# Graph layer on one core: output tile with four pair slots in place of two, and a semaphore for each

## The chip, the cores and the metric

The kernel runs on one core of a Trainium2 chip. The metric is device time in microseconds (us), the median over runs of the whole program. Engines are named as the profile names them: PE (matrix engine), PEld (its weight loads), DVE (vector), ACT (scalar), POOL (GpSimd), SP (sync). ACT, SP and POOL also issue DMA transfers; an issue is shown as ACTq, SPq or POOLq.

## The reference

`x` has 100,000 nodes of 128 float32 features; there are 25,000 edges, sorted by `dst`, each with a 128-wide attribute.

```python
h = maximum(layernorm(x), 0)
msg = relu(h[src] + edge_attr)
agg = segment_sum(msg, dst, num_segments=100000)
y = (1 + eps) * h + agg
out = x + relu(y @ W1 + b1) @ W2 + b2
```

## The kernel before

The nodes are cut into 196 blocks of 512 (four nodes in each of 128 partitions). Two blocks make a pair. Each pair has three windows of 128 edges, whose source rows are gathered from `x` in DRAM by indirect DMA (POOL, L422).

Every engine runs the same software pipeline, written as a list of steps, one per block. At step s an engine works on block s minus the lag of the stage. Within a step the order is the order of the code. The sequence of 24 steps (U = 24, the number of slots of `x_t`) is a loop body: steps 0 to 23 are written out, then a hardware loop (`Fori`) runs the body six times (steps 24 to 167), and the rest is written out to the end. So each engine jumps back to the start of the body five times, ahead of steps 48, 72, 96, 120 and 144. Four blocks make a batch, for which the scale factors of the layer norm are computed together. The stages, with their lags:

- POOL: gather the edge rows `xs_t` (0, L422), normalise them to `z_t` (6, L436, after the batch's factors).
- DVE: statistics of the block (0, L487) and of the gathered rows (0, L573). Then `add` (14, L674), which writes `o_t` from `ps_o` plus `x_t`. In the first step after a batch come the factors: `rstd` (L589, L595) and `nbias` (L599, lag 1 from the batch's last block). In odd steps come the selection matrices `sel` (6, L658), in even steps `m_lo` (7, L628) and the edge sum in `z_t` (5, L621).
- ACT: in even steps first `store` of a pair of `o_t` (18, L798) and then `load_x` (L313) of the pair that takes the freed `x_t` slots. After these come `copy_h`, `ps_h` to `hT` (11, L832), in each batch's last step the square root `std` (0, L807), the normalised block `h_t` (5, L819), `bias_relu`, `ps_u` to `uT` (12, L837), and in odd steps `m_hi` (6, L827).
- PE: four transposes and the edge matmuls into `ps_h` (10, L928 and L936), `up` with W1 into `ps_u` (11, L943), `down` with W2 into `ps_o` (13, L950 and L954). `ps_h`, `ps_u` and `ps_o` have two buffers each.
- SP: loads `pair_t` (0) and `ea_t` (4) with the edge starts, L336, twelve pair slots each.

`o_t` holds four blocks, so two pairs. At an even step s, `add` on DVE writes block s - 14 into the slot of block s - 18, and `store` on ACT at that same step s sends blocks s - 18 and s - 17 off. Before it writes, `add` waits until the last store of that slot has landed (`stored[k]`). `load_x` for a pair follows its `store` in the same step, on the same queue, and has no wait of its own.

The last two blocks overlap, so the last pair is stored with two DMAs (L793, L795), and ACT waits for all stores at the end. A second path, for edges that aren't sorted evenly, isn't run with these inputs.

Of the kernel before, what the change touches and what calls it, by code (L numbers as in the profile page):

```python
# [7 lines left out]
D = 128  # L8
# [3 lines left out]
TILES = 4  # L12
BLOCK = 128 * TILES
N_BLOCKS = -(-NODES // BLOCK)
# [4 lines left out]
N_PAIRS = N_BLOCKS // 2  # L19
# [17 lines left out]
U = 24  # L37
UP = U // 2
H_SLOTS = 12
Z_SLOTS = 6  # L40
M_SLOTS = 4

GE = 125
G_ROUNDS = EDGES // GE
# [32 lines left out]
def gnn_layer(nc, x, pairs, dst_flat, edge_attr, w1, b1, w2, b2, eps, out):  # L77
# [8 lines left out]
    fp32 = mybir.dt.float32  # L86
# [11 lines left out]
    with ctx:  # L98
        def sb(name, shape, dt):
            return ctx.enter_context(nc.sbuf_tensor(name, shape, dt))  # L100
# [4 lines left out]
        def sem(name):  # L105
            return ctx.enter_context(nc.semaphore(name))
# [7 lines left out]
        z_t = sb("z_t", [128, Z_SLOTS, WINS, D], fp32)  # L114
        m_hi = sb("m_hi", [128, M_SLOTS, WINS, D], fp32r)
        m_lo = sb("m_lo", [128, M_SLOTS, WINS, D], fp32r)
        sel = sb("sel", [128, M_SLOTS, WINS, TILES, WP], fp32r)
        rel = sb("rel", [128, UP, WINS], fp32)
        hT = sb("hT", [128, 4, BLOCK], fp32)
        uT = sb("uT", [128, 4, BLOCK], fp32)  # L120
        o_t = sb("o_t", [128, 4, TILES, D], fp32)
        NN = BATCH * TILES
        NS = NN + BATCH // 2 * WINS
        stats = sb("stats", [128, U // BATCH, NS, 3], fp32)
# [65 lines left out]
        pair_loaded = [sem(f"pair_loaded{i}") for i in range(UP)]  # L190
        ea_loaded = [sem(f"ea_loaded{i}") for i in range(UP)]
        xs_gathered = [[sem(f"xs_gathered{i}_{k}") for k in range(2)] for i in range(UP)]
        stored = [sem(f"stored{i}") for i in range(2)]
        stats_ready = sem("stats_ready")
        std_ready = sem("std_ready")
        rstd_ready = sem("rstd_ready")
# [48 lines left out]
        def ordinary(eng):  # L245


            eng.wait_ge(s_flag, 1)
            return eng.value_load(flag[0:1, 0:1], min_val=0, max_val=3)

        def pipeline(eng, step, lag):


            for c in range(U):
                step(0, c)
            with eng.Fori(1, ROUNDS) as i:
                for c in range(U):
                    step(i, c)
            for n in range(ROUNDS * U, N_BLOCKS + lag):
                step(n // U, n % U)  # L260
# [10 lines left out]
        def pair_no(i, c):  # L271

            return i * UP + c // 2

        def b2_by_dve(i, c):
            return isinstance(i, int) and i * U + c >= N_BLOCKS - B2_BY_DVE
# [7 lines left out]
        def no(i, c):  # L284

            return i * U + c
# [14 lines left out]
        def at_least(eng, sem, value):  # L301

            if not isinstance(value, int) or value > 0:
                eng.wait_ge(sem, value)
# [165 lines left out]
        def _(dve):  # L470
# [153 lines left out]
            def edge_low(i, c):  # L624

                s = c // 2 % M_SLOTS
                dve.wait_ge(hi_ready, pair_no(i, c) + 1)
# [24 lines left out]
            def select(i, c):  # L652
                p, s = c // 2, c // 2 % M_SLOTS
                dve.wait_ge(rel_ready, i * (U // BATCH) + c // BATCH + 1)
                at_least(dve, psh_ready, 2 * (pair_no(i, c) - M_SLOTS + 1))
                for w in range(WINS):
                    n = CUTS[w + 1] - CUTS[w]
                    last = ve.tensor_scalar(sel[:, s, w, :, 0:n], offs[:, :, 0:n], rel[:, p, w:w + 1], None, ALU.is_equal)  # L658
                last.then_inc(sel_ready, 1)
# [6 lines left out]

            def add(i, c):

                s = c % 4
                dve.wait_ge(pso_ready, no(i, c) + 1)  # L670
                at_least(dve, stored[s // 2], 16 * (i * (U // 4) + c // 4))
                if b2_by_dve(i, c):
                    dve.wait_ge(xb_ready, no(i, c) + 1 - (N_BLOCKS - B2_BY_DVE))
                ve.tensor_tensor(o_t[:, s, :, :].rearrange("p j f -> p (j f)"), ps_o[c % 2][:],  # L674
                                 x_t[:, c, :, :].rearrange("p j f -> p (j f)"), ALU.add).then_inc(o_ready, 1)

            def step(i, c):
                run(rows_stats, i, c)
                run(add, i, c, ADD_LAG)
                batch_ended = c % BATCH == 0  # L680
                if batch_ended:
                    run(move_base, i, c, 1)
                    run(reciprocals, i, c, 1)
                if b2_by_dve(i, c - B2_LAG):
                    run(add_b2, i, c, B2_LAG)
                if (c - SELECT_LAG) % 2 == 1:
                    run(select, i, c, SELECT_LAG)
                if batch_ended:
                    run(node_factor, i, c, 1)
                if (c - LOW_LAG) % 2 == 1:  # L690
                    run(edge_low, i, c, LOW_LAG)
                if batch_ended:
                    run(offsets, i, c, 1)
                if (c - SUM_LAG) % 2 == 1:
                    run(edge_sum, i, c, SUM_LAG)
                if isinstance(i, int) and by_dve(i, c - DVE_EDGES_LAG):
                    run(early_edges, i, c, DVE_EDGES_LAG)
                if batch_ended:
                    run(relative, i, c, 1)
# [85 lines left out]
        def _(act):  # L785
# [1 line left out]


            def store(i, c):
                k = c % 4 // 2  # L790
                act.wait_ge(o_ready, no(i, c) + 2)
                if isinstance(i, int) and no(i, c) == LAST - 1:
                    act.dma_start(out[(LAST - 1) * BLOCK:LAST * BLOCK, :].rearrange("(p j) f -> p (j f)", j=TILES),  # L793
                                  o_t[:, 2 * k, :, :].rearrange("p j f -> p (j f)")).then_inc(stored[k], 16)
                    act.dma_start(out[LAST * BLOCK:NODES, :].rearrange("(p j) f -> p (j f)", j=TILES),  # L795
                                  o_t[LAST_P0:128, 2 * k + 1, :, :].rearrange("p j f -> p (j f)")).then_inc(stored[k], 16)
                else:
                    act.dma_start(out[bass.ds(no(i, c) * BLOCK, 2 * BLOCK), :].rearrange("(b p j) f -> p b (j f)", b=2, j=TILES),  # L798
                                  o_t[:, 2 * k:2 * k + 2, :, :].rearrange("p b j f -> p b (j f)")).then_inc(stored[k], 16)
# [59 lines left out]
            def step(i, c):  # L859
                if isinstance(i, int) and i == 0 and c % 2 == 0 and X_EARLY + c < U:  # L860
                    load_x(act, 0, X_EARLY + c)
                if (c - STORE_LAG) % 2 == 0:
                    run(store, i, c, STORE_LAG)

                    if not (isinstance(i, int) and i * U + c < STORE_LAG):
                        run(lambda i, c: load_x(act, i, c), i, c, STORE_LAG - U)
                run(copy_h, i, c, COPY_LAG)
                if c % BATCH == BATCH - 1:
                    run(deviations, i, c)
                if isinstance(i, int) and i == 0:  # L870
                    for k in EARLY_NORM["step"].get(c, ()):
                        normalise(0, k)
                if not is_early(i, c - NORM_LAG):
                    run(normalise, i, c, NORM_LAG)
                run(bias_relu, i, c, RELU_LAG)
                if (c - HIGH_LAG) % 2 == 1:
                    run(edge_high, i, c, HIGH_LAG)
# [18 lines left out]
            with act.If(ordinary(act) == 0):  # L896
                pipeline(act, step, STORE_LAG)

                act.wait_ge(stored[0], 16 * (N_BLOCKS // 4))
                act.wait_ge(stored[1], 16 * (N_BLOCKS // 4 + 1))  # L900
            with act.Else():
                in_any_order()

# [117 lines left out]
```

## Time and profile before

| | |
|---|---|
| median of 3 runs | 688.24 us (687.89 to 689.78) |
| profiled execution | 687.85 us |
| its span, first to last instruction | 686.1 us |
| mean granted PE clock | 0.981 of full speed |
| DMA traffic | 142.38 MB, mean 208 GB/s |
| busy: PE, DVE, ACT, POOL | 597.4, 568.8, 574.5, 450.1 us |

"Busy" is the time in which an engine executes. Where the profile shows an idle stretch of an engine, it names in square brackets its length and what ended it (the releaser). "issue" stands for time in which no wait shows. A granted clock of 1.00 is 2.4 GHz, one of 0.50 is 1.2 GHz. The profiled execution lies 0.39 us below the median, and 1.75 us lie around its span.

### The profile page before, as it was taken

To read this page: it belongs to the slowest core of one execution; us is meant where nothing else is said; L and a number is where in the kernel's file an instruction comes from. 1 tells how busy PE (TensorE), PEld (TensorE's weight loads), DVE (VectorE), ACT (ScalarE), POOL (GpSimd) and SP (SyncE) were. 2 spreads that over 40 slices of the span, in tenths; PEclk is the share of its full clock that TensorE was granted. 3 is DMA by queue.
4 is the path that set the end of the run, shared out by engine and by line. 5 is a ranking of instruction groups with operands and counts; after the bars stand their busy time and mean duration, and the time that the engine had idled before them with its cause. 6 is when DMAs were issued, how large, how long until landed. Compare 5 with 4: busy or idle time off the path is not lost.

```text
span 686.1 us, 16325 instructions
## 1 busy us (share of the span) xinstructions
PE 597.4 (87%) x3661; PEld 472.9 (69%) x3723; DVE 568.8 (83%) x1489; ACT 574.5 (84%) x1330; POOL 450.1 (66%) x596
## 2 busy tenths in 40 slices
PE   1059999897999989998899979999799999899997
PEld 0048777676777767776777767777677777777785
DVE  6579898897888968898799879899789989889884
ACT  0976998996889878988898978998799899899992
POOL 1768767766776757677577666867567767667420
PEclk9999999998999989999999999999999999999999
DMA  6575777776777766786777757777577678665323
GB/s 202 156 193 138 225 242 228 222 230 200 226 219 219 247 181 207 232 239 189 221 223 216 247 180 235 228 232 226 172 249 237 209 234 249 213 216 176 107 94 143
DMA packets 148369, 142.38 MB, mean 208 GB/s; under 512 B 55375, under 2 KB 93516, under 8 KB 148308
## 3 DMA queue, kind: packets, MB, share of 16 engines
q10 hardware_dynamic: 52338, 99.64, 43.6%
q1 hardware_dynamic: 86562, 22.85, 14.6%
q0 software_dynamic: 9408, 19.29, 9.5%
q14 instruction: 49, 0.40, 0.2%
q8 instruction: 12, 0.20, 0.1%
HBM read 90.51 MB, written 51.20 MB: 207 GB/s over the span
## 4 chain that ended last, share of the span: by engine, by line
DVE 27%; DMA 17%; issue 17%; PE 15%; ACT 13%; ACTq 4%; SPq 3%; POOL 3%; DVEq 1%; POOLq 0%
DMA out<-o_t 15%; DVE stats L487 7%; ACT h_t L819 6%; PE ps_u L943 5%; PE ps_o L954 5%; DVE o_t L674 4%; DVE sel L658 4%; DVE z_t L621 3%; DVE m_lo L628 3%; ACT hT L832 3%; ACT uT L837 2%; DVE stats L573 2%; PE ps_h L936 2%; PE ps_h L928 2%; SPq L336 2%
## 5 line engine op out<-in xcount | busy, mean ns | idle before, releaser
L422 POOL DMA_INDIRECT xs_t<-in_x,pair_t x294 | 286.7, 975 | 84.8 <-issue 67.0
L819 ACT ACTIVATE h_t<-x_t,nbias,rstd 128x128 f32<-128x128 f32 x784 | 320.8, 485 | 2.5 <-DVE nbias L599 1.5
L954 PEld LDWEIGHTS ps_o<-w_sb,uT 128*128 128x128 f32 x1568 | 209.3, 194 | 72.7 <-issue 66.9
L943 PE MATMUL ps_u<-hT,w_sb 128*128 128x512 f32 x392 | 211.5, 622 | 41.7 <-ACT hT L832 41.6
L436 POOL TENSOR_SCALAR z_t<-xs_t,rstd,nbias 128x128 f32<-128x128 f32 x282 | 160.4, 572 | 120.8 <-DVE nbias L599 91.7
L954 PE MATMUL ps_o<-w_sb,uT 128*128 128x128 f32 x1568 | 209.7, 278 | 3.3
L674 DVE TENSOR_TENSOR o_t<-ps_o,x_t 128x512 f32<-128x512 f32 x196 | 133.1, 679 | 91.0 <-DMA out<-o_t 78.0
L487 DVE BATCH_NORM_STATS2 stats<-x_t 128x6 f32<-128x256 f32 x392 | 146.9, 417 | 0.0
L928 PE MATMUL ps_h<-ident,h_t 128*128 128x128 f32 x784 | 120.3, 277 | 19.9 <-issue 19.9
L936 PE MATMUL ps_h<-sel,m_hi 128*128 128x344 f32 (+1 forms) x392 | 126.4, 336 | 10.2 <-DVE m_lo L628 10.2
L832 ACT ACTIVATE hT<-ps_h 128x512 f32<-128x512 f32 x196 | 114.9, 586 | 23.7 <-issue 13.3
L837 ACT ACTIVATE uT<-ps_u,b_sb 128x512 f32<-128x512 f32 x196 | 132.1, 674 | 2.7 <-PE ps_u L943 2.7
L658 DVE TENSOR_SCALAR sel<-offs,rel 128x344 fp32r<-128x344 f32 (+1 forms) x294 | 128.0, 489 | 0.0
L936 PE MATMUL ps_h<-sel,m_lo 128*128 128x344 f32 (+1 forms) x392 | 109.9, 300 | 0.0
L928 PEld LDWEIGHTS ps_h<-ident,h_t 128*128 128x128 f32 x784 | 94.5, 144 | 22.0 <-issue 22.0
L943 PEld LDWEIGHTS ps_u<-hT,w_sb 128*128 128x128 f32 x392 | 64.5, 193 | 48.5 <-ACT hT L832 28.9
L936 PEld LDWEIGHTS ps_h<-sel,m_hi 128*128 128x128 f32 x392 | 75.9, 194 | 10.5 <-issue 10.5
L936 PEld LDWEIGHTS ps_h<-sel,m_lo 128*128 128x128 f32 x392 | 76.3, 195 | 0.0
L573 DVE BATCH_NORM_STATS2 stats<-xs_t 128x6 f32<-128x256 f32 x147 | 60.9, 414 | 12.7 <-DMA xs_t<-in_x,pair_t 11.6
L807 ACT ACTIVATE std<-stats,lneps 128x22 f32<-128x22 f32 (+1 forms) x49 | 15.8, 323 | 57.0 <-DVE stats L573 47.5
L628 DVE SCALAR_TENSOR_TENSOR m_lo<-z_t,m_hi 128x384 fp32r<-128x384 f32 x98 | 55.8, 570 | 1.7 <-ACT m_hi L827 1.7
L621 DVE SCALAR_TENSOR_TENSOR z_t<-z_t,ea_t 128x384 f32<-128x384 f32 x98 | 54.1, 552 | 0.0
(68 smaller groups left out, 191.4 us busy)
## 6 DMA issues: line engine op xcount, KB each, us to landing
out<-o_t ACTq DMA_DIRECT2D x97, 512.0 KB
x_t<-in_x ACTq DMA_DIRECT2D x91, 512.0 KB, 5.4
ea_t<-in_edge_attr SPq DMA_DIRECT2D x294, 64.0 KB, 2.7
pair_t<-in_pairs SPq DMA_DIRECT2D x294, 1.0 KB
xs_t<-in_x,pair_t POOLq DMA_INDIRECT x294, 4.5
x_t<-in_x SPq DMA_DIRECT2D x6, 512.0 KB, 8.5
x_t<-in_x ACTq DMA_DIRECT2D x2, 256.0 KB, 4.1
out<-o_t ACTq DMA_DIRECT2D x1, 256.0 KB
```

Of the source, the lines that this page charges most:

```text
L422: pool.indirect_dma_start(out=xs_t[:, p, w, :], out_offset=None, in_=x, in_offset=bass.IndirectOffsetOnAxis(ap=pair_t[:, p, w, 0:1], axis= ...
L436: last = nc.gpsimd.tensor_scalar(z_t[:, p % Z_SLOTS, w, :], xs_t[:, p, w, :], rstd[:, k, q:q + 1], nbias[:, k, q:q + 1], ALU.mult, ALU.add)
L487: last = ve.bn_stats(stats[:, k, o + j:o + j + 2, :].rearrange("p a b -> p (a b)"), x_t[:, c, j:j + 2, :].rearrange("p j f -> p f j"))
L658: last = ve.tensor_scalar(sel[:, s, w, :, 0:n], offs[:, :, 0:n], rel[:, p, w:w + 1], None, ALU.is_equal)
L674: ve.tensor_tensor(o_t[:, s, :, :].rearrange("p j f -> p (j f)"), ps_o[c % 2][:], x_t[:, c, :, :].rearrange("p j f -> p (j f)"), ALU.add). ...
L819: last = sc.activation(h_t[:, c % H_SLOTS, j, :], x_t[:, c, j, :], ACT.Relu, bias=nbias[:, k, o + j:o + j + 1], scale=rstd[:, k, o + j:o + ...
L832: sc.activation(hT[:, c % 4, :], ps_h[c % 2][:], ACT.Copy).then_inc(hT_ready, 1)
L837: sc.activation(uT[:, c % 4, :], ps_u[c % 2][:], ACT.Relu, bias=b1_sb[:]).then_inc(uT_ready, 1)
L928: te.matmul(ps[:, 128 * j:128 * j + 128], h_t[:, c % H_SLOTS, j, :], ident[:], is_transpose=True, start=(j == 0), stop=False, skip_group_c ...
L936: last = te.matmul(o, part[:, s, w, :], sel[:, s, w, :, first - CUTS[w]:end - CUTS[w]], start=False, stop=(w == pieces[-1][0] and part is ...
L943: te.matmul(ps_u[c % 2][:], w1_sb[:], hT[:, c % 4, :], start=True, stop=True).then_inc(psu_ready, 1)
L954: last = te.matmul(ps[:, 128 * j:128 * j + 128], uT[:, c % 4, 128 * j:128 * j + 128], w2_sb[:], start=(j == 0 and not with_b2), stop=(j == ...
```

## The change

`o_t` gets eight blocks (four pairs) in place of four, 8 KB more in each partition. The four pair slots have one semaphore each. `add` writes block c to slot c mod 8 and waits for the store of four pairs before, and `store` reads from the same slots. At the end ACT waits for four semaphores in place of two. Lags and orders are the same.

```diff
+O_SLOTS = 4
...
-        o_t = sb("o_t", [128, 4, TILES, D], fp32)
+        o_t = sb("o_t", [128, 2 * O_SLOTS, TILES, D], fp32)
...
-        stored = [sem(f"stored{i}") for i in range(2)]
+        stored = [sem(f"stored{i}") for i in range(O_SLOTS)]
...
             def add(i, c):
 
-                s = c % 4
+                s = c % (2 * O_SLOTS)
                 dve.wait_ge(pso_ready, no(i, c) + 1)
-                at_least(dve, stored[s // 2], 16 * (i * (U // 4) + c // 4))
+                at_least(dve, stored[s // 2], 16 * (i * (UP // O_SLOTS) + c // 2 // O_SLOTS))
...
             def store(i, c):
-                k = c % 4 // 2
+                k = c // 2 % O_SLOTS
...
-                act.wait_ge(stored[0], 16 * (N_BLOCKS // 4))
-                act.wait_ge(stored[1], 16 * (N_BLOCKS // 4 + 1))
+                for k in range(O_SLOTS):
+                    uses = (N_PAIRS - k + O_SLOTS - 1) // O_SLOTS
+                    act.wait_ge(stored[k], 16 * (uses + (k == (N_PAIRS - 1) % O_SLOTS)))
```

## Rows read from the trace of the kernel before

**Rows 1.** The page: the chain that ended last, by line.

```profile
DMA out<-o_t 15%; DVE stats L487 7%; ACT h_t L819 6%; PE ps_u L943 5%; PE ps_o L954 5%; DVE o_t L674 4%; DVE sel L658 4%; DVE z_t L621 3%; DVE m_lo L628 3%; ACT hT L832 3%; ACT uT L837 2%; DVE stats L573 2%; PE ps_h L936 2%; PE ps_h L928 2%; SPq L336 2%
```

**Rows 2.** Waits, 71 to 650.1 us: total, times, longest.

```profile
DVE o_t L674 <- DMA out<-o_t: 75.6, 49, 4.6
...
ACT std L807 <- DVE stats L573: 41.1, 36, 2.1
PE ps_u L943 <- ACT hT L832: 41.1, 39, 3.8
```

**Rows 3.** `up` on PE: its count from 71 to 650.1 us (two per block), then the timeline.

```profile
L943 PE MATMUL ps_u<-hT,w_sb x352: 590/592/1217, 71.5 to 647.5; 128*128 128x512 f32 x176
...
71.46 1.13 PE L943 MATMUL ps_u<-hT,w_sb 128*128 128x512 f32 x2 [0.45 <-ACT hT L832]
...
165.44 2.07 PE L943 MATMUL ps_u<-hT,w_sb 128*128 128x512 f32 x2 [3.84 <-ACT hT L832]
...
346.99 1.05 PE L943 MATMUL ps_u<-hT,w_sb 128*128 128x512 f32 x2
...
485.76 2.07 PE L943 MATMUL ps_u<-hT,w_sb 128*128 128x512 f32 x2 [3.39 <-ACT hT L832]
...
650.65 1.13 PE L943 MATMUL ps_u<-hT,w_sb 128*128 128x512 f32 x2 [0.55 <-ACT hT L832]
```

**Rows 4.** Windows: length, busy (count) of PE, PEld, DVE, ACT, POOL; PE clock, DMA share, GB/s.

```profile
335.18:346.99 11.81, 11.76 (x78) 9.42 (x78) 10.37 (x29) 9.99 (x24) 8.19 (x12) 1.00 0.65 194
...
165.44:171.28 5.84, 5.84 (x20) 4.53 (x21) 4.50 (x14) 5.09 (x12) 2.64 (x4) 0.50 0.72 224
...
407.12:411.65 4.53, 4.53 (x19) 3.21 (x20) 3.67 (x11) 4.42 (x11) 1.63 (x3) 0.66 0.39 137
...
600.99:604.04 3.05, 3.05 (x20) 2.45 (x21) 2.55 (x9) 3.05 (x8) 1.38 (x3) 1.00 0.79 261
```

**Rows 5.** ACT's timeline over one batch: start, us, instruction, idle before it.

```profile
337.65 0.32 ACT L807 ACTIVATE std<-stats,lneps 128x22 f32<-128x22 f32 x1 [1.67 <-DVE stats L573]
...
338.24 0.39 ACTq L798 DMA_DIRECT2D out<-o_t  x1
...
363.03 0.33 ACT L807 ACTIVATE std<-stats,lneps 128x22 f32<-128x22 f32 x1 [0.97 <-DVE stats L573]
...
375.55 0.32 ACT L807 ACTIVATE std<-stats,lneps 128x22 f32<-128x22 f32 x1 [1.00 <-DVE stats L573]
```

**Rows 6.** DVE's timeline over the same batch.

```profile
341.69 0.69 DVE L674 TENSOR_TENSOR o_t<-ps_o,x_t 128x512 f32<-128x512 f32 x1 [1.40 <-DMA out<-o_t]
...
343.31 0.18 DVE L599 SCALAR_TENSOR_TENSOR nbias<-stats,rstd 128x22 f32<-128x22 f32 x1
...
349.84 0.41 DVE L573 BATCH_NORM_STATS2 stats<-xs_t 128x6 f32<-128x256 f32 x1
...
354.51 0.69 DVE L674 TENSOR_TENSOR o_t<-ps_o,x_t 128x512 f32<-128x512 f32 x1 [1.50 <-DMA out<-o_t]
```

**Rows 7.** ACT around its jump to step 48, and the same `hT` at step 120.

```profile
161.89 0.51 ACT L827 ACTIVATE m_hi<-z_t 128x384 fp32r<-128x384 f32 x1
162.80 0.39 ACTq L798 DMA_DIRECT2D out<-o_t  x1
...
164.71 0.60 ACT L832 ACTIVATE hT<-ps_h 128x512 f32<-128x512 f32 x1 [2.31 <-issue]
...
406.39 0.60 ACT L832 ACTIVATE hT<-ps_h 128x512 f32<-128x512 f32 x1 [2.76 <-issue]
```

**Rows 8.** POOL's last gather of a batch; gathers' landing times, 330 to 360 and 180 to 240 us.

```profile
347.97 0.94 POOL L422 DMA_INDIRECT xs_t<-in_x,pair_t  x1 [0.30 <-issue]
...
DMA to landing us min/median/max: 2.7/4.6/4.9
...
DMA to landing us min/median/max: 2.7/4.7/5.7
```

**Rows 9.** DVE's last `add` instructions.

```profile
681.32 1.29 DVE L674 TENSOR_TENSOR o_t<-ps_o,x_t 128x512 f32<-128x512 f32 x2 [1.33 <-DMA out<-o_t]
```

## The prediction, written before the changed kernel was run

> **What bounds the kernel now.** I read the page's chain first. Its largest item is the store of `o_t`, 15% of the span [rows 1], which is unusual for a transfer that nothing reads afterwards. The waits tell who pays: DVE's `add` waits 75.6 us in 49 pieces for a store to land, nearly once for each of the 49 batches. Behind it ACT's `std` waits 41.1 us for DVE's statistics, and PE's `up` waits 41.1 us for ACT's `hT` [rows 2]. So one wait seems to travel from DVE over ACT to PE, and it must not be added up three times.
>
> The timelines show the loop it closes [rows 5, 6]. ACT's `std` starts at 337.65, when DVE's statistics are ready. ACT's queue issues the store 0.59 us later, at 338.24. DVE has been waiting for that store since 340.29 and starts `add` at 341.69, 3.45 us after the issue. From there DVE works without a break to the statistics of the batch's last block, whose last instruction ends at 349.84 + 0.41 = 350.25, 8.56 us after `add` began. Then ACT's next `std` can start, and the next store lands for the `add` of 354.51. The loop is 0.59 + 3.45 + 8.56 and 0.03 of hand-over, 12.6 us for four blocks; the two `std` at 363.03 and 375.55 stand 12.52 apart [rows 5].
>
> Now what each engine would need alone for four blocks:
> - PE: where it waits for nothing, `up` starts at 335.18 and four blocks later at 346.99, 11.81 us with 11.76 busy [rows 3, 4]. In this window and elsewhere the spacings of blocks alternate between 2.91 and 2.98, so a batch is 2 x (2.91 + 2.98) = 11.78 us.
> - ACT: 375.55 - 363.03 - 1.00 of waiting = 11.52 us [rows 5]. Over the undisturbed batches this lies between 11.5 and 11.8; I use 11.6.
> - DVE: 354.51 - 341.69 - 1.50 = 11.32 us [rows 6].
>
> PE is the slowest of the three, by 0.2 us over ACT, but the loop through the store is slower than all of them.
>
> **The account of the span that can change.** From the `up` at 71.46 to that at 650.65 there are 579.2 us and 352 / 2 = 176 blocks, 44 batches [rows 3], 13.16 us each. At 11.78 they would take 518.3. The 60.9 us between have two parts:
> - The five jumps of the loop body. At each, ACT stands idle 2.31 to 2.76 us (mean 2.56) before `hT`, with no wait showing and with the store issued late: 162.80 is after the start of `m_hi` at 161.89, where a normal batch has it 0.59 after `std` [rows 5, 7]. PE then waits 3.84 at the first and 3.39 at the last, 17.4 in the five, and its clock drops to 1.2 GHz: the next block takes 5.84 us at a granted clock of 0.50, or 4.53 where it is 0.66 on average [rows 3, 4]. The five blocks take 25.3 in place of 5 x 2.95 = 14.8, so 10.5 more. Together 27.9 us.
> - The rest, 60.9 - 27.9 = 33.0 us, is the loop through the store: some 0.8 us a batch, partly PE's short waits, partly the somewhat longer blocks behind each (3.05 with the clock at 1.00 [rows 4]).
>
> **The change part by part.**
> *Four slots, four semaphores.* `add` at step s now waits for the store that ACT issued at step s - 4, some 11.8 us before, against 3.45 us from issue to release [rows 5, 6]. Even at a jump, where the issue is late by 2 to 3 us, 5 us are left. The 75.6 us of DVE's waiting go to nearly zero. What PE gets of it is what counts: the 33.0 us go, since the next limit is PE's own 11.78.
>
> *The jumps.* The idle time of ACT before `hT` is ACT's own; the change has no part in it, and I leave it at 2.56. What changes is the margin ahead of it. PE needs `hT` one step after its transposes, a step being 2.95 us and `hT` 0.6, so ACT can slip by at most 2.3 us. It can't keep all of that, because `std` waits for statistics which DVE makes late: behind the `add` of the step before come `m_lo`, the edge sum and the statistics, which I read as 2.7 us, and `std` has at most 3.9 us from there (2.95 of the step and the 0.95 of PE's transposes and edge matmuls). That leaves 1.1 to 1.2. Between jumps ACT regains 6 x (11.78 - 11.6) = 1.1 us. So 2.56 - 1.1 = 1.4 us reach PE at each jump. PE has waited that long elsewhere (1.60 before 600.99) and the block after was 3.05 us at clock 1.00 [rows 4], so I take 0.25 for the block after and no drop of the clock: 5 x 1.7 = 8.3 us remain of 27.9. Bounds: 0, if the margin holds all of it, and 27.9, if all stays.
>
> *The next loop: gathers.* DVE's `nbias` (end 343.49) lets POOL go on, whose gather for the first block of the next batch is issued at 347.97, 4.48 later; it lands 4.6 after the issue (median), then come 0.41 of statistics, and `nbias` ends 1.80 after `add` begins (343.49 - 341.69) [rows 6, 8]. That is 11.29 us a batch, 0.5 under PE's. In the stretch from 180 to 240 the longest landing is 5.7 us [rows 8], which makes 12.4. So single batches will wait, and with 93% or more of ACT's and PE's time taken little is made up again. No row has the landing times at the faster pace, in which the same traffic passes in 7% less time. I take 2.5 us in all, near the low end, since the two medians of 4.6 and 4.7 leave room; bounds 0 and 0.6 us a batch.
>
> *End and start.* The last two `add` wait 1.33 us for a store [rows 9]; with four slots that store isn't theirs, so 1.3 us go. The two more end waits on ACT are for stores that landed long before: nothing. The register work for `add`'s threshold is the same count. Each is hidden behind the last store, and would cost well under 0.1 us if it weren't. Before 71.46 there is hardly a wait: nothing.
>
> Sum: 33.0 + 27.9 - 8.3 - 2.5 + 1.3 = 51.4 us. The profiled execution took 687.85, 0.39 under the median, so 636.4; I say 636. ACT alone gives a check: 44 x 11.6 + 5 x 2.56 = 523.2 against 579.2 is 56 us less, so nothing much under 631 unless ACT itself gets shorter.
>
> **The rivals.**
> - *PE isn't the bound, ACT is throughout.* PE's 11.76 busy of 11.81 would include time in which matmuls only wait in its pipeline. Then a batch is ACT's 11.6: 687.85 - 56.0 - 1.3 = 630.5. For it: `hT` is ready only some 0.1 us before some of the `up`. Against: the spacings of 2.91 and 2.98 stay the same where ACT has half a us to spare. The Trainium skill, Perfetto Trace Analysis, section Identifying the Most-Contended Engine, says that TensorE's matmul busy share is no good measure of how near the engine is to its limit, and points to weight-load time; that is 9.42 of 11.81 here [rows 4], so by that rule PE would have room. Chance 0.05.
> - *The gathers' loop takes over.* At landings of 5.6 to 5.7 us a batch is 12.3 to 12.4: 44 x 12.35 = 543.4, with the ACT idle at the jumps now in the shadow or adding up to 8 us. The result is 650 to 660, say 655. For it: 5.7 occurred, and traffic gets denser. Against: the medians of 4.6 and 4.7 [rows 8]. Chance 0.12.
> - *The jumps cost what they cost.* If ACT has no margin (its waits for the statistics eat it all), PE waits over 3 us again and its clock falls. 27.9 in place of 8.3: 656; half of it, 646. Against: ACT's idle time is at most 2.76 [rows 7], and today's 3.4 to 3.8 includes a debt from the store loop. Chance 0.09.
> - *Nothing changes.* The `add` wait would be DVE's spare time and PE's waits for `hT` would come from ACT's own load: 688. Against: ACT itself waits on DVE in every batch [rows 2, 5]. Chance 0.02.
> - *Slower.* Without the brake of the stores, stores, loads and gathers crowd together and the gather lands later. The place is DVE's statistics of `xs_t` waiting on the gather, once a batch. It decides from a batch of 13.2 us less 0.6 for the jumps, 12.6, so from a landing of 12.6 - 6.7 = 5.9 us as the median. At 6.2 the batch is 12.9: 44 x 0.3 = 13 us more, 701. Chance 0.03.
>
> **How the numbers follow.** The forecast's own case has 0.69 and reaches from 629 (jumps and gathers at 0 would be 687.85 - 33.0 - 27.9 - 1.3 = 625.7, but ACT's floor cuts it at about 630) to 645. With the ACT case, half of the jump case and part of the gathers' case, 629 to 653 leaves out under 2 in 10. A measurement of this kernel can tell about 0.3%, 2 us, from no change. Faster: 0.69 + 0.05 + 0.12 + 0.09 = 0.95; same 0.02; slower 0.03.
>
> **What would show it.** In the profile after: `add` has no releaser "DMA out<-o_t", except in single places; `std` stands 11.7 to 11.9 us apart in place of 12.6; the distance from the `up` of the same block as at 71.46 to that as at 650.65 is near 530; five waits of PE for `hT` of 1 to 2 us remain, and the granted clock shows no drops in mid-span. DVE's waiting moves to `ps_o` (PE), 0.1 to 0.5 us a step, since it now has work of 11.3 in 11.8. If waits on `xs_t` grow beyond 10 us in all, the gathers' case holds. If the clock falls five times again, the jumps' case holds. The prediction is wrong if ACT's batch gets longer than 11.8 by itself, or if PE's free batch isn't 11.78.

## The result, and the profile after

The changed kernel takes 653.88 us (median of 4 runs, 652.18 to 655.64) against 688.76 us for the kernel before in the same runs: a ratio of 0.949, 95% interval 0.946 to 0.952. It is 35 us faster. The forecast was 636 with a range of 629 to 653: the direction is right, the size too large by half, and the time just outside the range.

The profiled execution took 652.18 us, the fastest of the four, with a span of 650.4. Its page, chain by line, against [rows 1]:

```profile
PE ps_o L956 22%; PE ps_u L945 21%; PE ps_h L938 12%; PE ps_h L930 10%; PE ps_o L952 5%; DMA xs_t<-in_x,pair_t 4%; ACT h_t L820 4%; DVE stats L488 2%; DVE sel L659 1%; ACT hT L833 1%; POOL z_t L437 1%; DVE o_t L675 1%; ACTq L314 1%; DVE m_lo L629 1%; ACT m_hi L828 1%
```

The store is gone from the chain, and PE's lines make up 70% of it. The waits (total, times, longest), here over the whole span, where the kernel before has 78.0 us for the store, 47.5 for `std` and 41.6 for `hT` (the [rows 2] are for 71 to 650.1 us):

```profile
DVE o_t L675 <- PE ps_o L956: 41.7, 71, 4.9
...
ACT std L808 <- DVE stats L574: 27.0, 31, 3.4
...
DVE stats L574 <- DMA xs_t<-in_x,pair_t: 16.9, 19, 2.6
...
PE ps_u L945 <- ACT hT L833: 15.3, 8, 3.1
...
ACT hT L833 <- issue: 12.9, 5, 2.9
```

No wait for a store is left. DVE now waits for PE. PE still waits for `hT`, but in 8 pieces in place of 40. The timeline of `up` shows where they are; the block of 72.32 is that of 71.46 before, and 615.61 that of 650.65 [rows 3]:

```profile
72.32 1.13 PE L945 MATMUL ps_u<-hT,w_sb 128*128 128x512 f32 x2 [1.81 <-ACT hT L833]
...
158.56 1.12 PE L945 MATMUL ps_u<-hT,w_sb 128*128 128x512 f32 x2 [2.87 <-ACT hT L833]
163.20 1.05 PE L945 MATMUL ps_u<-hT,w_sb 128*128 128x512 f32 x2
...
303.70 1.02 PE L945 MATMUL ps_u<-hT,w_sb 128*128 128x512 f32 x2
309.88 1.97 PE L945 MATMUL ps_u<-hT,w_sb 128*128 128x512 f32 x2 [3.11 <-ACT hT L833]
314.59 1.02 PE L945 MATMUL ps_u<-hT,w_sb 128*128 128x512 f32 x2
...
615.61 1.12 PE L945 MATMUL ps_u<-hT,w_sb 128*128 128x512 f32 x2
```

The 44 batches take 615.61 - 72.32 = 543.3 us in place of 579.2. PE's own pace makes 518.3 of it, so 25.0 us are left of 60.9. Of these the five jumps hold 21.6: the waits are 2.87, 2.37, 3.11, 2.08 and 2.49 (12.9), and the blocks behind them take 4.64 to 4.71 in place of 2.95 (8.7 more). The windows of two such blocks show why, as in [rows 4]: a granted clock of 0.64 on average (before, 0.50 and 0.66 in the two of [rows 4]), between the levels of 1.2 and 2.4 GHz.

```profile
309.88:314.59 4.71, 4.71 (x19) 3.40 (x20) 0.77 (x2) 4.71 (x12) 4.00 (x7) 0.64 0.90 275
158.56:163.20 4.64, 4.64 (x20) 4.04 (x21) 1.62 (x4) 4.64 (x12) 4.02 (x6) 0.64 0.97 285
```

The rest of the 44 batches misses PE's pace by only 3.4 us. So the loop through the store was cut as forecast, and the jumps kept most of their price. ACT's timeline around the jump to step 96, against [rows 7]:

```profile
302.10 0.60 ACT L833 ACTIVATE hT<-ps_h 128x512 f32<-128x512 f32 x1
303.38 0.33 ACT L808 ACTIVATE std<-stats,lneps 128x22 f32<-128x22 f32 x1 [0.68 <-issue]
303.61 1.63 ACT L820 ACTIVATE h_t<-x_t,nbias,rstd 128x128 f32<-128x128 f32 x4
305.15 0.67 ACT L838 ACTIVATE uT<-ps_u,b_sb 128x512 f32<-128x512 f32 x1
305.72 0.51 ACT L828 ACTIVATE m_hi<-z_t 128x384 fp32r<-128x384 f32 x1
306.83 0.39 ACTq L799 DMA_DIRECT2D out<-o_t  x1
307.41 0.44 ACTq L314 DMA_DIRECT2D x_t<-in_x  x1
309.16 0.60 ACT L833 ACTIVATE hT<-ps_h 128x512 f32<-128x512 f32 x1 [2.93 <-issue]
```

`hT` is due by about 306.0 (the next `up` would start at 303.70 + 2.91 = 306.6). From `std` to `hT` it takes 5.78 us, of which 3.45 pass before the store is issued; in a usual batch the store follows `std` by 0.59 [rows 5].

### The profile page after: what moved, and what is told of

Its sections match the earlier page's. It is cut to its first block, busy times and chain, and to the rows that moved or that the text cites. A ratio compares the mean times of both kernels' runs of the same rounds, so it can differ in the third digit from the quotient of the medians.

```text
span 650.4 us, 16385 instructions
## 1 busy us (share of the span) xinstructions
PE 591.6 (91%) x3723; PEld 469.6 (72%) x3723; DVE 566.7 (87%) x1489; ACT 571.6 (88%) x1330; POOL 453.3 (70%) x596
## 4 chain that ended last, share of the span: by engine, by line
PE 70%; DVE 9%; ACT 7%; DMA 5%; issue 5%; ACTq 2%; POOL 2%; DVEq 0%; SPq 0%; POOLq 0%
PE ps_o L956 22%; PE ps_u L945 21%; PE ps_h L938 12%; PE ps_h L930 10%; PE ps_o L952 5%; DMA xs_t<-in_x,pair_t 4%; ACT h_t L820 4%; DVE stats L488 2%; DVE sel L659 1%; ACT hT L833 1%; POOL z_t L437 1%; DVE o_t L675 1%; ACTq L314 1%; DVE m_lo L629 1%; ACT m_hi L828 1%
## 5 line engine op out<-in xcount | busy, mean ns | idle before, releaser
L945 PE MATMUL ps_u<-hT,w_sb 128*128 128x512 f32 x392 | 207.5, 611 | 15.6 <-ACT hT L833 15.3
L437 POOL TENSOR_SCALAR z_t<-xs_t,rstd,nbias 128x128 f32<-128x128 f32 x282 | 162.8, 581 | 82.0 <-DVE nbias L600 60.9
L675 DVE TENSOR_TENSOR o_t<-ps_o,x_t 128x512 f32<-128x512 f32 x196 | 134.8, 688 | 51.4 <-PE ps_o L956 41.7
L833 ACT ACTIVATE hT<-ps_h 128x512 f32<-128x512 f32 x196 | 115.6, 590 | 21.0 <-issue 12.9
L659 DVE TENSOR_SCALAR sel<-offs,rel 128x344 fp32r<-128x344 f32 (+1 forms) x294 | 116.4, 450 | 0.0
L938 PEld LDWEIGHTS ps_h<-sel,m_hi 128*128 128x128 f32 x392 | 75.5, 193 | 10.6 <-issue 10.6
L574 DVE BATCH_NORM_STATS2 stats<-xs_t 128x6 f32<-128x256 f32 x147 | 61.1, 416 | 18.6 <-DMA xs_t<-in_x,pair_t 16.9
L952 PE MATMUL ps_o<-b_rows,b_ones 128*128 128x512 bf16 x184 | 70.7, 384 | 0.0
L629 DVE SCALAR_TENSOR_TENSOR m_lo<-z_t,m_hi 128x384 fp32r<-128x384 f32 x98 | 58.2, 594 | 1.7 <-ACT m_hi L828 1.7
```

The costliest lines, as they stand in the source:

```text
L437: last = nc.gpsimd.tensor_scalar(z_t[:, p % Z_SLOTS, w, :], xs_t[:, p, w, :], rstd[:, k, q:q + 1], nbias[:, k, q:q + 1], ALU.mult, ALU.add)
L833: sc.activation(hT[:, c % 4, :], ps_h[c % 2][:], ACT.Copy).then_inc(hT_ready, 1)
L938: last = te.matmul(o, part[:, s, w, :], sel[:, s, w, :, first - CUTS[w]:end - CUTS[w]], start=False, stop=(w == pieces[-1][0] and part is ...
L945: te.matmul(ps_u[c % 2][:], w1_sb[:], hT[:, c % 4, :], start=True, stop=True).then_inc(psu_ready, 1)
```

## The experiments

The ratios are to the kernel before in the same runs, with 95% intervals. "Over PE's pace" is the time from the `up` at about 71 us to the one 176 blocks later, less 518.3, in the profiled execution; "PE waits" are its waits for `hT` within it (behind the first of the two `up`), and "drops" the falls of the granted clock within it. e1 and e3 have one more drop at its very start, in the block of the first `up`, behind a gather that came late; its cost (1.7 and 1.6 us) is in their "over PE's pace". The last three columns are of one execution each, while the median is of four or more.

| kernel | median us | ratio (interval) | over PE's pace | PE waits | drops |
|---|---|---|---|---|---|
| before | 688.76 | 1 | 60.9 | 41.2 | 5 |
| the change | 653.88 | 0.949 (0.946 to 0.952) | 25.0 | 13.5 | 5 |
| e1 three slots | 652.47 | 0.952 (0.949 to 0.955) | 22.9 | 12.3 | 4 |
| e2 two slots, store lag 16 | 648.56 | 0.944 (0.941 to 0.947) | 22.6 | 13.2 | 5 |
| e3 no jump | 633.43 | 0.923 (0.919 to 0.926) | 6.0 | 1.8 | 0 |
| e4 copy_h first | 640.88 | 0.934 (0.932 to 0.937) | 14.0 | 11.1 | 0 |
| e5 room only | 687.92 | 1.001 (0.998 to 1.003) | 63.1 | 41.9 | 5 |
| e6 two slots, no jump | 672.61 | 0.979 (0.975 to 0.983) | 45.0 | 34.0 | 0 |
| e7 e3 and e4 | 633.13 | 0.920 (0.916 to 0.924) | 9.4 | 6.2 | 1 |
| e8 e7 and store lag 16 | 631.56 | 0.918 (0.914 to 0.922) | 6.6 | 5.5 | 0 |
| e9 jump in mid-batch | 632.98 | 0.921 (0.916 to 0.925) | 6.2 | 3.2 | 0 |
| e10 two jumps | 647.43 | 0.941 (0.936 to 0.946) | 19.8 | 7.7 | 2 |
| e11 std last | 644.87 | 0.938 (0.933 to 0.944) | 16.3 | 10.6 | 3 |
| e12 e9 and e11 | 625.75 | 0.908 (0.906 to 0.911) | 0.6 | 0.3 | 0 |

**What the slots are for: e1, e2 and e5.**

```diff
-O_SLOTS = 4
+O_SLOTS = 3
```

> Three pair slots in place of four. Theory (a loop through the store was cut): add at step s then waits for the store issued two steps before, some 5.9 us, against 3.45 us from issue to release, so the wait is gone in steady state and shows only where ACT's store issue is late at a jump of the loop body. Expected: within 1 us of the kernel with four slots (653 to 655 us), add waits for stores under 5 us in all. Rival (the depth matters in proportion, as stores take turns with other traffic): halfway, 660 to 672 us, with add waiting 20 us or more.

652.5 us: three slots do what four do, and no wait of `add` for a store shows in the profile, at the jumps either.

The next edit is made on the kernel before, with its two slots:

```diff
-STORE_LAG = 18
+STORE_LAG = 16
```

> The kernel before (two slots) with the stores two steps earlier (lag 16 in place of 18). Theory: what counts is the distance between the store's issue and the add that takes its slot, not the number of slots; the distance becomes two steps, 5.9 us against 3.45, so the same gain as three slots, 653 to 657 us. Rival: ACT's queue is now held by the store's wait for add (one step before), and ACT, with under 2% of spare time, loses what DVE gains: 670 us or more, with new waits of ACT on o_t.

Two slots with an earlier store do it too, and no wait for a store shows. Distance in steps is what counts, by either way. ACT wasn't held by the stores: no wait of ACT for `add` shows, and its `hT` idles 15.2 us in all for "issue", against 12.9. That e2 is 0.8% faster than e1 wasn't forecast, and it took 648.6 where 653 to 657 were expected. Their 44 batches are alike (22.6 and 22.9 over PE's pace); of the 1.65 us between the two profiled executions 1.3 lie ahead of them, where e1 has the late gather. The rest of the 3.9 us between the medians isn't explained, and e8 against e7 (0.918 and 0.920, intervals overlapping) doesn't show such a gain.

And this one too:

```diff
-        o_t = sb("o_t", [128, 4, TILES, D], fp32)
+        o_t = sb("o_t", [128, 8, TILES, D], fp32)
```

> The kernel before with o_t of eight blocks of which only the first four are used: the memory of the change without its slots, so that everything behind o_t lies 8 KB further. Theory: where the tiles lie has no effect, same as the kernel before within 0.3%. Rival (part of the gain or loss comes from where the tiles lie): a difference of 0.5% or more.

The room alone, and the moved tiles behind it, do nothing.

**Are the jumps the 21.6 us: e3, e6 and e10.** In e3 the loop is taken out, with `ROUNDS` set to 1, so that the last line writes out every step.

```diff
             for c in range(U):
                 step(0, c)
-            with eng.Fori(1, ROUNDS) as i:
-                for c in range(U):
-                    step(i, c)
             for n in range(ROUNDS * U, N_BLOCKS + lag):
```

> Four slots, and the 196 steps written out with no hardware loop, so no jump (addresses become constants too). Theory: 21.6 of the 25.0 us by which the changed kernel misses PE's own pace of 11.78 us a batch lie at the five jumps (12.9 us of PE waiting for hT and 8.7 us of half clock). Expected: 654 - 21.6 = 632 us, 630 to 635, one stretch of full clock, ACT's idle before hT of 2.2 to 2.9 us gone. Rival (the jumps only uncover a shortage that ACT, at 11.6 of 11.78 us a batch, or the gathers have anyway, and the loss comes back elsewhere): 642 us or more.

633.4 us, the ratio 0.923, in the range that was expected. By the ratios that is 18 us off, and in the profiles 19.0 us (25.0 to 6.0), a little less than the 21.6 of the jumps. `hT`'s idle for "issue" is gone but for 0.4 us. In the same stretch of ACT, where the jump to step 48 was, the store follows `std` by 0.63 us and `hT` by 2.75:

```profile
154.60 0.32 ACT L805 ACTIVATE std<-stats,lneps 128x22 f32<-128x22 f32 x1 [1.42 <-DVE stats L571]
155.23 0.43 ACTq L796 DMA_DIRECT2D out<-o_t  x1
155.69 0.49 ACTq L311 DMA_DIRECT2D x_t<-in_x  x1
157.35 0.58 ACT L830 ACTIVATE hT<-ps_h 128x512 f32<-128x512 f32 x1
```

The same edit on the kernel before (two slots):

> The kernel before (two slots) with all steps written out, no jump. Theory: two separate losses, the loop through the store (12.6 us a batch) and the jumps. Without jumps the 44 batches take 44 x 12.6 = 554 in place of 579 us, so 25 us less than before: 660 to 665 us, with add still waiting about 1.4 us for a store once a batch, 60 us or more in all. The four slots are then worth 28 to 32 us against the kernel with four slots and no jump. Rival (the jump sets off the waits for stores, which fade without it): 640 to 650 us.

672.6 us, not 660 to 665. `add` waits for stores as expected (61.3 us), and quiet batches take 12.4, but others take up to 14.7 and the mean is 563.2 / 44 = 12.8.

```profile
DVE o_t L671 <- DMA out<-o_t: 61.3, 57, 2.0
ACT std L804 <- DVE stats L570: 58.2, 44, 3.2
...
PE ps_u L940 <- ACT hT L829: 35.0, 45, 2.7
```

So the loop through the store alone costs 45.0 - 6.0 = 39 us, where the forecast gave it 33.0, and the jumps alone 25.0 - 6.0 = 19. That is 58 and 6.0 of neither, 64 against the 60.9 of both: the two losses nearly add up. Part of the batches' waiting may have been hidden by the jumps, but single executions of one of these kernels lie up to 3.7 us apart, so the 3 us don't show it.

```diff
-            with eng.Fori(1, ROUNDS) as i:
-                for c in range(U):
-                    step(i, c)
+            with eng.Fori(0, (ROUNDS - 1) // 2) as m:
+                for r in range(2):
+                    for c in range(U):
+                        step(m * 2 + (r + 1), c)
```

> Four slots, the loop body twice as long (48 steps), so two jumps in place of five. Theory: the loss goes with the number of jumps, 21.6 / 5 = 4.3 us each: 654 - 3 x 4.3 = 641 us, 639 to 643, with two waits of 2 to 3 us and two drops of the clock. Rival (the gain without a loop comes from something else in the written-out code, constant addresses and thresholds, which this kernel doesn't have): about 652 us, with the loss between jumps grown.

647.4 us, between the two. With 48 steps in the body each jump is dearer. PE itself now stands still there, 1.15 and 1.46 us before its transposes with no wait showing, before it waits for `hT`; the jump and the slow block behind it cost (7.38 + 5.82 + 6.18 + 4.70 - 4 x 2.95) / 2 = 6.1 us each. The change's jumps, taken the same way from the spacings of `up`, cost 4.5. The stretches between lost 7.5 us in place of 2.7. The median is over the 639 to 643 that were expected, and why the stretches lost more is open. So "the loss goes with the number of jumps" holds only in direction.

```profile
226.57 1.05 PE L957 MATMUL ps_o<-w_sb,uT 128*128 128x128 f32 x8
228.78 0.66 PE L931 MATMUL ps_h<-ident,h_t 128*128 128x128 f32 x4 [1.15 <-issue]
...
232.88 2.07 PE L946 MATMUL ps_u<-hT,w_sb 128*128 128x512 f32 x2 [2.94 <-ACT hT L834]
```

**Why a jump reaches PE in full: e4, e9 and e11.**

```diff
             def step(i, c):
...
+                run(copy_h, i, c, COPY_LAG)
                 if (c - STORE_LAG) % 2 == 0:
                     run(store, i, c, STORE_LAG)
...
-                run(copy_h, i, c, COPY_LAG)
```

> Four slots; in ACT's even steps copy_h stands ahead of store and load_x. Theory: at a jump hT waits for the jump itself and then for the issue of two DMAs that stand ahead of it in the queue (about 1.2 to 2 us of the 2.2 to 2.9 us idle time). With hT first, ACT's idle time before hT at a jump falls to about 1 to 1.5 us, PE's wait to about 1 us, and the clock doesn't drop: 654 - 5 x (1.3 + 1.7) = about 639 us, 636 to 644. Rival (nearly all of the delay is the jump and its instruction fetch): idle time of 2 us or more stays ahead of hT, the clock drops stay, 650 to 655 us.

640.9 us, in the range that was expected. Here is a jump in it, on ACT and then on PE:

```profile
300.15 0.60 ACT L833 ACTIVATE hT<-ps_h 128x512 f32<-128x512 f32 x1 [0.65 <-issue]
300.39 0.43 ACTq L799 DMA_DIRECT2D out<-o_t  x1
302.08 0.40 ACTq L314 DMA_DIRECT2D x_t<-in_x  x1
302.66 1.65 ACT L820 ACTIVATE h_t<-x_t,nbias,rstd 128x128 f32<-128x128 f32 x4 [1.91 <-issue]
```

```profile
300.88 1.12 PE L945 MATMUL ps_u<-hT,w_sb 128*128 128x512 f32 x2 [0.49 <-ACT hT L833]
305.41 1.12 PE L945 MATMUL ps_u<-hT,w_sb 128*128 128x512 f32 x2 [1.33 <-ACT hT L833]
```

ACT loses about the same time (0.65 + 1.91 = 2.56), but in two pieces, with one `hT` between them. PE waits 0.49 and 1.33 in place of 3.11, and its clock stays at 2.4 GHz through all five jumps. The idle time left before the first `hT` is 0.31 to 0.65 us, under the 1 to 1.5 that were expected: most of what `hT` waits for at a jump of the change are the issues of the two DMAs ahead of it, 1.87 to 2.33 us from the store's issue to `hT`. PE's waits hardly shrink in sum (11.1 for 13.5): the 11.0 us between this kernel and the change are mostly the 8.7 of the slow clock.

```diff
-            for c in range(U):
-                step(0, c)
+            for n in range(U + 3):
+                step(n // U, n % U)
             with eng.Fori(1, ROUNDS) as i:
-                for c in range(U):
-                    step(i, c)
-            for n in range(ROUNDS * U, N_BLOCKS + lag):
+                for c in range(3, U + 3):
+                    step(i + c // U, c % U)
+            for n in range(ROUNDS * U + 3, N_BLOCKS + lag):
```

> Four slots, the loop kept with its five jumps, but the body begins three steps later, so that each jump falls ahead of the last step of a batch (no store and no load_x behind it, and three steps after the last std) in place of right behind that step. Theory (the queue theory): ACT issues in order and is held at std until DVE's statistics come; from there to hT at a jump it takes a fixed 5.2 to 5.8 us (3.3 to the store, in place of 0.6 in a usual batch, then two DMA issues), longer than the 2.95 us of a step, so PE waits 2 to 3 us whatever ACT's load is. With the jump in mid-batch ACT's queue has run ahead and has no DMA to issue: idle before hT under 1 us, PE's waits for hT under 0.5 us each, no drop of the clock, 632 to 638 us. Rival (any jump costs ACT 2.2 us or more of idle time, and ACT has no spare time to hide it): 648 us or more.

633.0 us, as fast as with no jump at all (0.921 and 0.923), with all five jumps still there. So a jump isn't dear in itself. In step 51, which now follows the first jump, ACT goes from `uT` to `hT` to `std` with no idle time, and the store's issue, one step later in the list, comes 0.78 us behind `std`:

```profile
161.79 0.69 ACT L838 ACTIVATE uT<-ps_u,b_sb 128x512 f32<-128x512 f32 x1
162.36 0.60 ACT L833 ACTIVATE hT<-ps_h 128x512 f32<-128x512 f32 x1
163.00 0.33 ACT L808 ACTIVATE std<-stats,lneps 128x22 f32<-128x22 f32 x1
163.24 0.86 ACT L820 ACTIVATE h_t<-x_t,nbias,rstd 128x128 f32<-128x128 f32 x2
163.78 0.42 ACTq L799 DMA_DIRECT2D out<-o_t  x1
```

Two of PE's waits in the stretch are over the 0.5 us that were expected, 0.59 and 1.02. The edit takes the jump away from the wait for the statistics and from the two DMA issues at once; e4 alone, which only puts `hT` ahead of the issues, got 11.0 of these 18.8 us.

```diff
                 run(copy_h, i, c, COPY_LAG)
-                if c % BATCH == BATCH - 1:
-                    run(deviations, i, c)
...
                 run(bias_relu, i, c, RELU_LAG)
+                if c % BATCH == BATCH - 1:
+                    run(deviations, i, c)
                 if (c - HIGH_LAG) % 2 == 1:
```

> Four slots; in ACT's step std comes after the normalised block and bias_relu, just ahead of m_hi. So 2.3 us of ACT's work no longer lie between std and the next hT. Queue theory: ACT's issue is still held at std until the statistics come and the jump still begins only then, so hT comes the same 5 us or so after std, PE still waits about 2 us or more at each jump, the clock still drops: 648 to 656 us; ACT's own idle time before hT grows to 4 us or more. Rival (margin theory: ACT's work between std and hT is what uses up the step): PE's waits at the jumps fall below 0.7 us and the clock stays: 633 to 642 us.

The waits at the jumps came about as the queue theory said, the time didn't. At the jump to step 72, ACT has little left to execute behind `std`, idles 3.83 us, and PE waits 2.08:

```profile
223.29 0.33 ACT L808 ACTIVATE std<-stats,lneps 128x22 f32<-128x22 f32 x1
223.50 0.53 ACT L828 ACTIVATE m_hi<-z_t 128x384 fp32r<-128x384 f32 x1
225.77 0.39 ACTq L799 DMA_DIRECT2D out<-o_t  x1
226.35 0.54 ACTq L314 DMA_DIRECT2D x_t<-in_x  x1
227.85 0.60 ACT L833 ACTIVATE hT<-ps_h 128x512 f32<-128x512 f32 x1 [3.83 <-issue]
```

From `std` to `hT` it is 4.56 us (3.75 to 4.93 at the five jumps, 5.09 to 5.78 in the change), although 2.3 us of work were taken out from between. `std` itself now starts 0.5 to 1.1 us after DVE's statistics are there; counted from the end of the statistics, `hT` comes after 4.8 to 5.5 us, against 5.1 to 5.8 in the change. PE's five waits are 1.75 to 2.44, so the rival's "below 0.7" is out. ACT's idle time, 3.00 to 4.20 us, reached the expected 4 at one jump only.

The time of 644.9 lies between the two ranges, 648 to 656 and 633 to 642, and belongs to neither. In the profiled execution, which with 641.95 us was the fastest of four, only three of the five waits brought the clock down (about 3.4 us less than in the change), the waits at the jumps are 2.3 us shorter, and between the jumps PE waited nowhere. Two of the four executions took 646.8 and 646.9 at a lower mean clock (0.986 and 0.988 against 0.991), so this kernel's time also depends on how often the clock falls.

**Both orders: e12** is e9 with the edit of e11.

> Four slots, jumps in mid-batch, and std behind bias_relu: the two orders that the last runs point to, together. With the jumps in mid-batch 6.2 us over PE's own pace were left; with std last no wait of PE for hT was left outside the jumps. Theory (PE's own pace of 11.78 us a batch is the floor): 688 - 60.9 + 1 to 3 us = 626 to 629 us, full clock throughout, hardly any wait of PE. Rival (the late nbias delays the gathers, and both effects don't add): 631 to 634 us, with waits of DVE on xs_t above 20 us.

625.75 us (five runs, 624.82 to 626.76), 0.908 of the kernel before, 28 us under the change and a hair under the 626 to 629 that were expected. The 44 batches take 518.9 us, 0.6 over PE's pace; DVE waits 22.4 us for gathers, which was the rival's sign, and PE doesn't notice. In the windows (columns as in [rows 4]) PE is busy without a gap:

```profile
200.00:600.00 400.00, 400.00 (x2588) 319.26 (x2587) 380.79 (x989) 392.45 (x918) 303.09 (x399) 1.00 0.77 237
```

e7 (copy_h first on top of no jump) and e8 (the store lag of 16 on top of that) brought nothing that these runs can tell from e3.

> Four slots, no jump, and copy_h ahead of store and load_x. Theory: copy_h first helps only at the jumps, so nothing is left for it: the same as without it, 630 to 635 us. Rival (the order also spares PE waits elsewhere): under 629 us.

> The one before with the stores two steps earlier as well (lag 16), four slots. Theory: nothing waits for stores any more, so their time has no effect on the steady batches; what differs is the start, where the next x blocks are asked for two steps earlier: 627 to 634 us. Rival (two slots with lag 16 was 0.8% faster than three slots with lag 18 because earlier stores and loads mix better with the gathers): 3 us or more below the run without it.

## Where the prediction was right and where it was wrong

- **The loop through the store: right.** 12.6 us a batch, made of issue, landing and 8.56 us of DVE's work, was the pace. With four slots every wait for a store is gone, and between the jumps the batches run at nearly PE's pace. The forecast gave it 33.0 us; between the jumps at most 3.4 are left, so about 30 came. With no jumps in either kernel the same loop was worth 39 (e6 and e3). The waits were 49 in the 44 batches of the stretch, and not nearly one for each of 49 batches, as I read them. e1 and e2 show that two steps of distance do it, whether by slots or by the lag.
- **PE's own pace of 11.78 us a batch: right**, and it is the floor. e12 holds it over 44 batches. The rival in which ACT and not PE was the bound is out: in e12 PE is busy 400.00 us of 400, ACT 392.45, and a batch takes 11.79, not 11.6. The Trainium skill, Perfetto Trace Analysis, section Identifying the Most-Contended Engine, would judge PE's room by the share of peak arithmetic and by its weight loads. These are busy 319.26 us of 400 here, so by them PE would have room. The measurement decides: with every other engine in time, PE did this work no faster.
- **The jumps: the wrong step.** The sentence was that ACT has 1.1 to 1.2 us of margin behind `std` and regains 1.1 us between jumps, "so 2.56 - 1.1 = 1.4 us reach PE at each jump", with no drop of the clock: 8.3 us. They cost 21.6. The step that failed is the 1.1 us of ACT's idle time that was to be absorbed: ACT stood idle 12.9 us at the five jumps and PE waited 12.9 us, so all of it got through. Of the 13.3 us too little, 5.9 are these waits and 7.4 the slower clock behind them. This term alone is 13.3 of the 15.7 us by which the profiled execution missed the forecast's gain (51.4 against 35.7). The idle time of ACT was right (2.24 to 2.93, forecast 2.56); the margin was not. I had counted it at `std`'s own step and set ACT's mean load of a step against it. But between `std` and the next `hT` stands ACT's heaviest stretch: with `std` itself, four `h_t`, `uT` and `m_hi` it takes 2.75 us until `hT` starts in a usual batch, and 0.6 for `hT`: 3.35 in a step of 2.95. The 0 to 0.8 us by which `std` started ahead of the `up` of its step were used up by that. Regained time doesn't help either, since each `std` is released by DVE again: in all 44 batches of the change it starts at most 0.06 us after the end of DVE's statistics, so ACT's lead is set anew in every batch.
- **What a jump costs looks like a time of the queue, not of the load.** ACT's instructions are issued in order and ahead of execution: in a usual batch the store is issued 0.59 us after `std` starts, while four `h_t`, `uT` and `m_hi` are not yet finished. The Trainium skill, TensorE: Matmul & The Clock Gate, section "Architectural detail: the array is 16× 32×32, not 1× 128×128", gives ScalarE an instruction queue of 8 that is strictly first in, first out. The trace fits it: these are six instructions, fewer than eight. If the wait of `std` holds the issue too, the jump begins only when the statistics come; from there to `hT` it took 5.1 to 5.8 us in the change. e11 took work away from there and PE's waits stayed at 1.75 to 2.44 us; e9 moved the jump away from `std` and they vanished. The profile doesn't show the issue being held, nor what fills the 3.2 to 3.6 us from the statistics to the store's issue, so this part is the reading that fits best and isn't shown. Shown is that the place of the jump decides (e9), and the order of `hT` and the DMA issues behind it (e4).
- **The clock.** I expected it to stay up, by the wait of 1.60 us that did it no harm [rows 4]. The waits at the jumps were 2.08 to 3.11 in place of 1.4, and it fell five times, 8.7 us. The rival "the jumps cost what they cost" had the right mechanism, no margin on ACT and a falling clock, though a wait of over 3 us came only once. It gave 646 at half its price and 656 at all of it. The measured 21.6 of 27.9 lies between, and its chance of 0.09 was far too low: it was the only rival in which one unshown number, ACT's margin, decided 20 us.
- **The gathers: about right in size.** 2.5 us were set aside; 3.4 are all that is lost between jumps, whether by the gathers or not, and 0.9 more before the stretch, where `up` at 72.32 comes 0.86 later than before behind a gather (DVE waits 2.63 for it at 65.94). DVE's waits for gathers rose from 11.6 to 16.9 us in the whole span, mostly unseen by PE. The sign "beyond 10 us in all" for the gathers' case was a bad one: the kernel before was over it already, and the gathers' loop never took over. The other sign, the clock falling five times, came true.
- **The end**: 1.3 us were forecast for the last two `add`; from the last `up` of the stretch to the end of the span it takes 34.8 us in place of 35.5, so 0.7 came.
- "Nothing changes" and "slower" had no support.

## What to carry to other kernels

A transfer on a loop's chain costs its whole latency each time round; look for the buffer whose reuse closes the loop, and give it the distance of one latency, by slots or by sending earlier, and no more. When one loop is cut, price the next one at its heaviest stretch and not at its mean load: an engine at 98% has no margin where a wait has just lined it up. A jump of a hardware loop belongs where its engine's queue has run ahead, away from a wait and from DMA issues (moved away from both at once), which here was worth as much as writing the whole loop out.

## What the runs showed of the hardware that was not expected

- The granted clock doesn't fall by the length of a wait alone. In e6 it stayed at 1.00 after a wait of 2.66 us and in e1 after one of 2.32, while in e1 waits of 2.32 and even 1.91 at other jumps brought it down. In e11 it stayed up after 2.19 and 1.75 and fell after 2.08, 2.17 and 2.44. In e7, which has no jump, it fell once, after 2.22.
- A body of 48 steps made PE stop at the jump by itself, 1.15 and 1.46 us, where a body of 24 steps showed no such stop on PE. Why wasn't tried.
- Written out, the steps let ACT issue a little earlier: in e3 the store's issue comes 0.35 or 0.36 us behind `std` in 37 of 44 batches (the lines above show one of the two with 0.63), in the change 0.58 to 0.67 inside the loop and 0.33 to 0.36 in the part that is written out behind it. PE gained nothing by it that shows: e3 and e9 take the same time.
